# Last feed-forward phase: the quantised rows turned by DMA, the down product one tile later, the input chain half a tile earlier

## The chip, the cores and the metric

The program runs on one core of a Trainium2 chip. Its time is the device time of one execution in microseconds (us). Five engines work beside each other, each through its own list of instructions in order, and wait for each other through semaphores: PE multiplies matrices (TensorE), DVE (VectorE), ACT (ScalarE) and POOL (GpSimd) work on rows, and SP only issues DMA transfers.

## What is computed

Four layers follow each other on 2048 rows of 512 numbers (16 tiles of 128 rows): linear attention, a feed-forward layer, softmax attention, and a second feed-forward layer. Each adds its result to the rows. Only the last one, called phase d in the kernel, is touched:

```
def bit_linear(x, w, b):
    gamma_x = jnp.clip(jnp.max(jnp.abs(x), axis=-1, keepdims=True), 1e-05, None)
    scale_x = 127.0 / gamma_x
    x_dq = jnp.clip(jnp.round(x * scale_x), -128.0, 127.0) / scale_x
    x_ste = x + jax.lax.stop_gradient(x_dq - x)
    gamma_w = jnp.clip(jnp.mean(jnp.abs(w)), 1e-05, None)
    w_dq = jnp.clip(jnp.round(w / gamma_w), -1.0, 1.0) * gamma_w
    w_ste = w + jax.lax.stop_gradient(w_dq - w)
    return jnp.einsum('bsd,hd->bsh', x_ste, w_ste) + b
gate = jax.nn.silu(bit_linear(x, gate_w, gate_b))
val = bit_linear(x, val_w, val_b)
return bit_linear(gate * val, out_w, out_b)
...
x = x + _L1_ffn_ref(_layernorm(x, axis=-1), ...)
```

The rows have 512 columns, the hidden layer has 2048. The weights are one of -1, 0 and 1 (times one scale), and the rows are rounded to whole numbers within 127, so both go into the products as bf16.

## The kernel before

Phase d runs over n = 0 to 16. Tile n has a front (n below 16) and, in the same turn, the middle of tile n-1. The weights lie in SBUF. The order of the work is that of the code: each engine has a function `tile` that issues its share of a turn, and nothing else reorders it.

The **input chain** of a tile: SP loads the rows (x_ln, one buffer); DVE takes mean and variance (`x_moments`), POOL the inverse root (`rstd_of`), DVE normalises (xn), takes the largest absolute value of each row, its step and its inverse (`x_scale`), ACT multiplies and rounds by adding a large constant (xq_f) and subtracts it into bf16 (xq); PE turns the four 128x128 blocks into PSUM and ACT copies them to xqT (`evict_xT`). It runs two tiles ahead.

The **front**: PE makes gate and up products of each half of the hidden columns (`products`, 8 matmuls of 128x512 for each of the four: gate 0, up 0, gate 1, up 1), each into its own PSUM area of two banks. DVE adds the bias and scales (`gate_up_biased`, d_gate and d_up), ACT applies silu, POOL multiplies both into d_h, DVE takes the maximum of each half (`h_max_of`) and makes step and inverse (h_top, h_step, h_inv), ACT scales and adds the constant in place in d_h (L1024), POOL subtracts it into hq (L1080). In the turn after, PE turns the 16 blocks of hq (`hq_T`) into area 0, ACT copies them to hqT in two pieces of 8 blocks (L989, L1012), and PE makes the **down product** (`down`, 16 matmuls) into one bank of area 2. DVE turns it into y = product x scale + x_res (L1173), where POOL has added the bias to x_res (L1074), and SP stores it to the output.

The phase begins inside the last turn of the attention: first and second input chain, and the loads of the weights, are issued there.

Of the kernel before, what the change touches and what calls it, by code (L numbers as in the profile page):

```python
# [720 lines left out]
def ffn_program(nc, d, t, width, biased, ternary, src, dst, w_scale, area, ident=None, up_free=None):  # L725


    HC = width // P
# [30 lines left out]
    if not biased:  # L759
        hq, hqT, gate, h = hidden_buffers()  # L760
        x_res = t.sb("x_res", [P, D])
        y_stats, y_moments, y_var, y_rstd = t.sb("y_stats", [P, 6]), t.sb("y_moments", [P, 2]), t.sb("y_var", [P, 1]), t.sb("y_rstd", [P, 1])
        yn = t.sb("yn", [P, D])
        y, ynT = t.sb("y", [P, D]), t.sb("ynT", [P, KC, P])

    full = t.sems("full", "xqT ynT gate up hqT_lo hqT y")
    done = t.sems("done", "xqT ynT gate up hqT_lo hqT_hi y")
# [15 lines left out]
    y_ps = y_T if biased else area[1][:, 0:D]  # L783
# [21 lines left out]
    def sync(sp):  # L805
# [47 lines left out]
    def tensor(pe):  # L853
# [16 lines left out]
        def first_half():  # L870

            pe.wait_ge(done["xqT"], 1)
            for half_no, w, a, name in ((0, w_up, 1, "up"), (0, w_gate, 0, "gate"), (1, w_up, 1, "up")):
                if half_no == 0:
                    pe.wait_ge(loaded[name], 16)
                products(half_no, w, a).then_inc(full[name], 1)

        def products(half_no, w, a):
            for q in range(2):
                col = half_no * H2 + q * Q4  # L880
                for c in range(KC):
                    mm = pe.matmul(area[2 * half_no + a][:, q * 512:q * 512 + Q4], xqT[:, c, :],  # L882
                                   w[:, c, col:col + Q4], start=(c == 0), stop=(c == KC - 1))
            return mm

        def front_and_transposes(n, k):
            front, mid, late, next_x, _ = parts(k)
            if front:
# [3 lines left out]
                for half_no in range(2):  # L892
                    for w, a, name in ((w_gate, 0, "gate"), (w_up, 1, "up")):
# [14 lines left out]
                        products(half_no, w, a).then_inc(full[name], 1)  # L908
# [16 lines left out]
            if late:  # L925
# [38 lines left out]
    def scalar(act):  # L964
# [6 lines left out]
        def quantise_x(n, k):  # L971
# [4 lines left out]
            if biased:  # L976
                act.wait_ge(ln["xq_f"], n + 1)
                if k > 0:
                    act.wait_ge(full["xqT"], n)
                act.activation(xq[:, :], xq_f[:, :], ACT.Identity, bias=minus_magic).then_inc(ln["xq"], 1)  # L980
        def evict_xT(n):
            act.wait_ge(full["xqT"], n + 1)
            act.copy(flat(xqT), x_area(n)[:, 0:D]).then_inc(done["xqT"], 1)
# [45 lines left out]
    def gpsimd(pool):  # L1029
# [6 lines left out]
        def rstd_of(chain, mom, v, r, n):  # L1036
# [3 lines left out]
            pool.tensor_tensor(r[:, :], v[:, :], half, ALU.pow).then_inc(chain["rstd"], 1)  # L1040

        def round_x(n, k):
# [3 lines left out]
            if k > 0:  # L1046
# [41 lines left out]
    def vector(dve):  # L1088
# [11 lines left out]
        def x_moments(n):  # L1100
            dve.wait_ge(loaded["x"], 16 * (n + 1))
            moments_of(ln, stats, moments, x_ln, n + 1)

        def x_scale(n, k):

            if k > 0:
                dve.wait_ge(ln["xq_f"], n)
            normalise(ln, xn, x_ln, moments, rstd, n + 1)
# [30 lines left out]
        def gated(n, half_no, k):  # L1139
# [3 lines left out]
            if half_no == 0 and k > 0:  # L1143
# [961 lines left out]
```

## Time and profile before

| | us |
|---|---|
| median of 3 runs | 1755.67 (1752.79 to 1757.34) |
| the profiled execution | 1753.26 |
| its span, first to last instruction | 1751.5 |
| first gate eviction of phase d, tile 0 | 1543.79 |
| gate eviction of tile 15 | 1727.70 |
| last y eviction | 1746.83 |

In the 40 slices PE is 80 to 90% busy or more nearly everywhere. Phase d is the last eighth or so: there POOL, which is below 70% busy before, stands at 80% and DVE at 90%, beside PE. All times in a timeline are counted from the start of the span. A start plus a duration of one row need not be the start of the next: instructions on one engine overlap by some tens of ns, and a matmul's end is modelled.

### The profile page before, as it was taken

How to read it: one execution, taken by the hardware profiler on the slowest of the kernel's cores; microseconds unless marked ns; L12 is line 12 of the kernel's file. 1: busy time of each engine (PE TensorE's matmuls, PEld its weight loads, DVE VectorE, ACT ScalarE, POOL GpSimd, SP SyncE). 2: the span in 40 equal slices, each digit the busy share in tenths (PEclk: the TensorE clock that was granted, in tenths of full speed). 3: DMA queues.
4: the chain of work that ended last, by engine and by line, in shares of the span. 5: the costliest groups of instructions: out<-in, count | busy, mean ns of one | idle time of the engine just before them, and what ended most of it. 6: DMA issues, size and time to landing. Idle time of an engine off the chain costs nothing.

```text
span 1751.5 us, 29464 instructions
## 1 busy us (share of the span) xinstructions
PE 1670.3 (95%) x9988; PEld 1352.9 (77%) x9988; DVE 1283.5 (73%) x2805; ACT 1043.4 (60%) x2094; POOL 835.9 (48%) x870
## 2 busy tenths in 40 slices
PE   7999999899888999999999999999999999889997
PEld 6999999655456888988889888888888888744443
DVE  4333666488677687797878878778787777789996
ACT  4654555366566566675656656656576565556665
POOL 1111111255466546365453644635546354358886
PEclk9999999899998999999999999999999999899999
DMA  8754666522443211214212123131223311232121
GB/s 291 280 233 188 239 248 259 212 90 96 141 135 137 85 61 53 92 49 152 66 61 84 49 86 133 49 97 48 74 71 121 97 48 64 87 132 73 55 73 43
DMA packets 94082, 203.67 MB, mean 116 GB/s; under 512 B 8336, under 2 KB 42128, under 8 KB 89616
## 3 DMA queue, kind: packets, MB, share of 16 engines
q1 hardware_dynamic: 93968, 202.22, 33.0%
q8 instruction: 64, 1.05, 0.3%
q14 instruction: 50, 0.41, 0.1%
HBM read 157.23 MB, written 44.96 MB: 115 GB/s over the span
## 4 chain that ended last, share of the span: by engine, by line
PE 52%; DVE 7%; POOL 6%; issue 3%; ACT 1%; DVEq 0%; POOLq 0%
PE c_A L65 17%; PE c_D L65 8%; PE c_C L65 5%; PE c_B L65 5%; PE c_B L1468 3%; POOL d_h L1067 2%; PE c_C L1468 2%; PE c_C L1459 2%; PE c_D L1459 2%; PE d_ps L882 2%; PE c_A L1459 2%; PE c_B L1459 1%; DVE d_up L1136 1%; POOL d_x_res L1074 1%; DVE d_gate L1133 1%
## 5 line engine op out<-in xcount | busy, mean ns | idle before, releaser
L1635 ACT ACTIVATE c_probs<-c_probs,c_n_bias,c_q_scale 128x384 f32<-128x384 f32 (+1 forms) x256 | 192.5, 754 | 173.8 <-DVE c_n_bias L1903 172.0
L1774 POOL TENSOR_TENSOR c_k_sse<-c_k_ss,c_consts 128x2 f32<-128x2 f32 x64 | 12.5, 195 | 444.1 <-DVE c_k_ss L1858 444.0
L1914 DVE TENSOR_SCALAR c_probs<-c_probs,c_p_inv 128x384 f32<-128x384 f32 (+1 forms) x256 | 104.7, 452 | 4.6
L65 PE MATMUL c_D<-c_wq_hi,c_xnT_hi 128*128 128x512 f32 x256 | 105.8, 413 | 0.0
L65 PE MATMUL c_D<-c_wq_hi,c_xnT_lo 128*128 128x512 f32 x256 | 100.5, 392 | 0.0
L65 PE MATMUL c_D<-c_wq_lo,c_xnT_hi 128*128 128x512 f32 x256 | 99.8, 390 | 0.0
L1854 DVE TENSOR_TENSOR c_oT_lo<-c_A,c_oT_hi 128x512 fp32r<-128x512 f32 x64 | 44.2, 691 | 73.6 <-ACT c_oT_hi L1649 73.4
L65 PE MATMUL c_A<-c_probsT_hi,c_v_hi 128*128 128x512 f32 x224 | 89.5, 399 | 0.0
L65 PE MATMUL c_A<-c_probsT_lo,c_v_hi 128*128 128x512 f32 x224 | 89.0, 397 | 0.0
L65 PE MATMUL c_A<-c_probsT_hi,c_v_lo 128*128 128x512 f32 x224 | 88.9, 397 | 0.0
L1762 POOL TENSOR_TENSOR c_q_rows<-c_q_a,c_q_b 128x512 f32<-128x512 f32 x64 | 82.9, 1295 | 6.9 <-POOL c_q_b L1758 3.8
L1877 DVE TENSOR_SCALAR c_k_rows<-c_k_a,c_k_rms 128x128 f32<-128x128 f32 x64 | 84.3, 1356 | 0.0
L1756 POOL TENSOR_TENSOR c_q_a<-c_q_raw,c_q_cos 128x512 f32<-128x512 f32 x64 | 82.8, 1293 | 1.6 <-ACT c_q_raw L1596 1.5
L1067 POOL TENSOR_TENSOR d_h<-d_gate,d_up 128x1024 f32<-128x1024 f32 x32 | 75.4, 2360 | 13.2 <-DVE d_up L1136 8.9
L1744 POOL TENSOR_TENSOR c_ctxT_lo<-c_raw_ctx,c_ctxT_hi 128x1024 fp32r<-128x1024 f32 x32 | 76.1, 2378 | 0.3
L1608 ACT ACTIVATE c_sq<-c_q_raw 128x128 f32<-128x128 f32 x256 | 76.0, 305 | 0.1
L548 POOL TENSOR_TENSOR a_ctxT_lo<-a_ctx_raw,a_ctxT_hi 128x1024 fp32r<-128x1024 f32 x8 | 18.8, 2353 | 119.0 <-ACT a_ctxT_hi L445 119.0
L65 PE MATMUL c_A<-c_wkv_hi,c_xnT_hi 128*128 128x256 f32 x256 | 72.6, 284 | 1.2 <-DVE c_s_max L1896 1.2
L65 PE MATMUL c_A<-c_wkv_ctx_hi,c_ctxT_hi 128*128 128x256 f32 x256 | 72.5, 283 | 0.0
L65 PE MATMUL c_A<-c_wkv_hi,c_xnT_lo 128*128 128x256 f32 x256 | 72.4, 283 | 0.0
L65 PE MATMUL c_A<-c_wkv_ctx_lo,c_ctxT_hi 128*128 128x256 f32 x256 | 72.4, 283 | 0.0
L65 PE MATMUL c_A<-c_wkv_ctx_hi,c_ctxT_lo 128*128 128x256 f32 x256 | 72.4, 283 | 0.0
(301 smaller groups left out, 5866.9 us busy)
## 6 DMA issues: line engine op xcount, KB each, us to landing
a_ffn_raw<-in_ffn_w SPq DMA_DIRECT2D x8, 3072.0 KB, 17.2
a_ffn_raw<-in_ffn_w SPq DMA_DIRECT2D x8, 2496.0 KB, 10.7
c_raw_xn<-xnT SPq DMA_DIRECT2D x64, 256.0 KB, 3.3
c_raw_ctx<-in_ctxT SPq DMA_DIRECT2D x32, 512.0 KB, 4.8
c_x_res<-xw SPq DMA_DIRECT2D x32, 512.0 KB, 3.7
xw<-c_y SPq DMA_DIRECT2D x32, 512.0 KB, 3.2
ffn_ternary<-a_ffn_out SPq DMA_DIRECT2D x4, 1536.0 KB, 15.2
ffn_ternary<-a_ffn_out SPq DMA_DIRECT2D x4, 1248.0 KB, 8.1
```

The lines of the kernel that those rows point to most:

```text
L65: mm = pe.matmul(out, a, b, start=(k == 0), stop=(k == n - 1))
L1067: pool.tensor_tensor(hid(h, half_no), hid(gate, half_no), hid(up, half_no), ALU.mult).then_inc(hs["prod"], 1)
L1459: mm = pe.matmul(out, qT[x][:, h, tt * P:tt * P + P], keysT[z][:, 0:kb, :].rearrange("p k c -> p (k c)"), start=(k == 0), stop=(k == 2))
L1468: mm = pe.transpose(t_area[u][:, o:o + P], probs[:, u, j, k * P:k * P + P], ident[:, :])
L1608: ins = act.activation(sq[:, cols], q_raw[:, tt, cols], ACT.Square, scale=float(HD1) ** -0.5, accum_out=q_ss[:, tt, h:h + 1])
L1635: ins = act.activation(probs[:, u, j, 0:kb * P], probs[:, u, j, 0:kb * P], ACT.Exp, bias=n_bias[:, u, j:j + 1], scale=q_scale[:, u // 2, h ...
L1744: pool.tensor_tensor(flat(ctxT[1]), flat(raw_ctx), f32(flat(ctxT[0])), ALU.subtract).then_inc(done["ctx"], 1)
L1756: pool.tensor_tensor(q_a[:, :, :], rows, cos_w, ALU.mult)
L1762: pool.tensor_tensor(q_rows[:, tt, :], q_a[:, :, :].rearrange("p a b -> p (a b)"), q_b[:, :, :].rearrange("p a b -> p (a b)"), ALU.add).th ...
L1854: dve.tensor_tensor(dst_pair[1], ps_ap, f32(dst_pair[0]), ALU.subtract).then_inc(out_sem, 1)
L1877: ins = dve.tensor_scalar(k_rows[:, TB + tt, :], k_a[:, tt, :], k_rms[:, 0, tt:tt + 1], None, ALU.mult)
L1914: ins = dve.tensor_scalar(row, row, p_inv[:, u, j:j + 1], None, ALU.mult)
```

## The change

In phase d only:

- **Transposes by DMA.** The blocks of xq (from tile 1 on) and of hq (up to tile 14) are turned by `dma_start_transpose` from SBUF to SBUF: one for xq, two of 8 blocks each for hq, all issued by SP. The transposes on PE and ACT's copies out of PSUM go, but for xq of tile 0 and hq of tile 15. xqT has two buffers, hqT has one.
- **The down product a turn later.** That of tile n-2 stands in turn n, between the up product of half 0 and the gate product of half 1. Its result lies in the second bank of area 3, where the up product of half 1 goes: so it waits until up 1 of tile n-1 is evicted, and up 1 of tile n waits until y of tile n-2 is made. DVE makes that y after the eviction of up 0.
- **The input chain.** The normalisation moves from DVE to ACT (x * rstd + nbias, after the silu of half 0), and POOL makes nbias, one more instruction. The moments of tile n+3 stand at the end of DVE's turn n (those of tile 2 in turn 0, after up 0), and the maximum, step and inverse of tile n+2 between DVE's maxima of the two halves of h. SP loads x_ln of tile n+3 in turn n.
- **Rounding of h.** POOL subtracts the constant for half 0 alone, ACT for half 1.
- SP's turn is: store y of tile n-2, load x_res of tile n-1, load x_ln of tile n+3, turn xq of tile n+2, turn the two halves of hq of tile n.

```diff
+        def turn_x(n):
+            sp.wait_ge(ln["xq"], n + 1)
+            if n > 1:
+                sp.wait_ge(full["up"], 2 * (n - 1))
+            sp.dma_start_transpose(xqT_of(n)[:, :, :], xq[:, :]).then_inc(turned["x"], 16)
+
+        def turn_hq(n):
+            if n > 0:
+                sp.wait_ge(full["y"], n)
+            sp.wait_ge(hs["hq"], n + 1)
+            sp.dma_start_transpose(hqT[:, 0:LO, :], hq[:, 0:LO * P]).then_inc(turned["lo"], 16)
+            sp.wait_ge(hs["hq1"], n + 1)
+            sp.dma_start_transpose(hqT[:, LO:HC, :], hq[:, LO * P:width]).then_inc(turned["hi"], 16)
...
-    y_ps = y_T if biased else area[1][:, 0:D]
+    y_ps = area[3][:, D:2 * D] if skew else y_T if biased else area[1][:, 0:D]
...
+        def crossbar_front(n, k):
+            front, mid, late, _, _ = parts(k)
+            if front:
+                if n > 0:
+                    pe.wait_ge(turned["x"], 16 * n)
+                else:
+                    pe.wait_ge(done["xqT"], 1)
+                for half_no in range(2):
+                    for w, a, name in ((w_gate, 0, "gate"), (w_up, 1, "up")):
...
+                        if n > 0:
+                            pe.wait_ge(done[name], 2 * n - 1 + half_no)
+                        if skew and n > 1 and (half_no, a) == (1, 1):
+                            pe.wait_ge(done["y"], n - 1)
...
+                        products(half_no, w, a, xqT_of(n)).then_inc(full[name], 1)
+                    if skew and half_no == 0 and n > 1:
+                        pe.wait_ge(done["up"], 2 * n)
+                        last_product(n - 2)
```

ACT's turn, from the silu of half 0, and POOL's, from the rounding of h:

```diff
+                    if skew and prep and half_no == (0 if n else 1):
+                        normalise_x(n + 2)
...
+            if skew and prep:
+                quantise_x(n + 2, 2)
...
+                act.wait_ge(hs["inv"], n + 1)
+                for half_no in range(2):
+                    act.activation(hid(h, half_no), hid(h, half_no), ACT.Identity, bias=magic, scale=h_inv[:, :]).then_inc(hs["hq_f"], 1)
+                if not (skew and n == NT - 1):
+                    act.wait_ge(hs["hq_f"], 2 * n + 2)
+                    if n > 0:
+                        act.wait_ge(turned["hi"], 16 * n)
+                    act.activation(hid(hq, 1), hid(h, 1), ACT.Identity, bias=minus_magic).then_inc(hs["hq1"], 1)
...
+            if front and not (skew and n == NT - 1):
+                pool.wait_ge(hs["hq_f"], 2 * n + 1)
+                if n > 0:
+                    pool.wait_ge(turned["lo"], 16 * n)
+                    pool.wait_ge(turned["hi"], 16 * n)
+                pool.tensor_tensor(hid(hq, 0), hid(h, 0), magic.unsqueeze(2).broadcast_to([P, 2, Q4]),
+                                   ALU.subtract).then_inc(hs["hq"], 1)
+            if skew and n + 3 < NT:
+                rstd_of(ln, moments, var, rstd, n + 4)
...
+        def skewed_tile(n):
+            front, _, _, next_x, prep = parts(n)
+            if front:
+                gate_up_biased(n, 0, n)
+            if n == 0:
+                x_moments(2)
+            if n > 1:
+                y_row(n - 2)
+            if n > 0:
+                dequant_h(n - 1, n > 1)
...
+            gate_up_biased(n, 1, n)
+            h_max_of(n, 0)
+            if next_x:
...
+                dequant_x(n + 1)
+            if prep:
+                x_scale(n + 2, 2)
+            h_max_of(n, 1)
+            h_chain(n)
+            if n + 3 < NT:
+                x_moments(n + 3)
```

DVE, one turn in the middle of the phase, before (d_gate and d_up are the evictions, d_h_max the two maxima of h, d_stats the moments of the rows two tiles ahead):

```order
L1133 SCALAR_TENSOR_TENSOR d_gate<-d_ps,d_x_dq,d_gate_b 128x1024
L1136 SCALAR_TENSOR_TENSOR d_up<-d_ps,d_x_dq,d_up_b 128x1024
L1150 TENSOR_REDUCE d_h_max<-d_h 128x1
L1090 BN_STATS d_stats<-d_x_ln 128x6
L1092 MEMSET d_consts 128x1
L1093 BN_AGGR d_stats<-d_stats 128x2
L1150 TENSOR_REDUCE d_h_max<-d_h 128x1
L1200 TENSOR_SCALAR d_h_top<-d_h_max 128x1
L1204 TENSOR_SCALAR d_h_step<-d_h_top 128x1
L1208 RECIPROCAL d_h_inv<-d_h_step 128x1
L1173 SCALAR_TENSOR_TENSOR d_y<-d_ps,d_h_dq,d_x_res 128x512
```

The same stretch of DVE now, from up 0 to the chain of h:

```order
L1391 SCALAR_TENSOR_TENSOR d_up<-d_ps,d_x_dq,d_up_b 128x1024
L1448 SCALAR_TENSOR_TENSOR d_y<-d_ps,d_h_dq,d_x_res 128x512
L1529 TENSOR_SCALAR d_h_dq<-d_h_step,w_scale 128x1
L1388 SCALAR_TENSOR_TENSOR d_gate<-d_ps,d_x_dq,d_gate_b 128x1024
L1391 SCALAR_TENSOR_TENSOR d_up<-d_ps,d_x_dq,d_up_b 128x1024
L1407 TENSOR_REDUCE d_h_max<-d_h 128x1
L1374 TENSOR_SCALAR d_x_dq<-w_scale,d_x_step 128x2
L1365 TENSOR_REDUCE d_x_max<-d_xn 128x1
L1369 TENSOR_SCALAR d_x_step<-d_x_max 128x1
L1371 RECIPROCAL d_x_inv<-d_x_step 128x1
L1407 TENSOR_REDUCE d_h_max<-d_h 128x1
```

The y row moved from behind the chain of h to between the evictions of the halves, and the row maximum of the input stands between the two maxima of h, where the moments stood; DVE's normalisation is gone from its turn.

PE, one turn before (d_xq and d_hq are turned by products with the identity):

```order
L863 MATMUL d_ps<-d_ident_b,d_hq 128x128 x8
L882 MATMUL d_ps<-d_w_up,d_xqT 128x512 x8
L863 MATMUL d_ps<-d_ident_b,d_hq 128x128 x8
L858 MATMUL d_ps<-d_ident_b,d_xq 128x128 x4
L950 MATMUL d_ps<-d_w_down,d_hqT 128x512 x16
```

and PE now, a whole turn:

```order
L952 MATMUL d_ps<-d_w_gate,d_xqT 128x512 x8
L952 MATMUL d_ps<-d_w_up,d_xqT 128x512 x8
L1010 MATMUL d_ps<-d_w_down,d_hqT 128x512 x16
L952 MATMUL d_ps<-d_w_gate,d_xqT 128x512 x8
L952 MATMUL d_ps<-d_w_up,d_xqT 128x512 x8
```

The 20 transposes are gone and the down product stands in the middle of the four others. SP's turn now has three transposes behind its loads:

```order
L884 DMA out<-d_y 128x512
L887 DMA d_x_res<-xw 128x512
L854 DMA d_x_ln<-xw 128x512
L861 DMA_TRANSPOSE d_xqT<-d_xq 128x4x128
L868 DMA_TRANSPOSE d_hqT<-d_hq 128x8x128
L870 DMA_TRANSPOSE d_hqT<-d_hq 128x8x128
```

Before it had a store and two loads; each of the next turn's three now stands behind the transposes of hq.

## Rows read from the trace of the kernel before

**Rows 1.** Windows: length, busy and count of each engine, PE clock, DMA.

```profile
1618.47:1630.80 12.33, 11.64 (x70) 5.75 (x69) 11.21 (x21) 8.20 (x9) 10.70 (x8) 1.00 0.20 63
1540.00:1560.00 20.00, 16.57 (x85) 8.12 (x84) 16.16 (x26) 10.81 (x12) 9.34 (x7) 1.00 0.44 165
```

**Rows 2.** Timeline of DVE, one turn: start, duration, line, what, idle before.

```profile
1618.47 1.28 DVE L1133 SCALAR_TENSOR_TENSOR d_gate<-d_ps,d_x_dq,d_gate_b 128x1024 f32<-128x1024 f32 x1
...
1620.87 1.27 DVE L1133 SCALAR_TENSOR_TENSOR d_gate<-d_ps,d_x_dq,d_gate_b 128x1024 f32<-128x1024 f32 x1
1622.28 1.28 DVE L1136 SCALAR_TENSOR_TENSOR d_up<-d_ps,d_x_dq,d_up_b 128x1024 f32<-128x1024 f32 x1
1623.59 1.22 DVE L1150 TENSOR_REDUCE d_h_max<-d_h 128x1 f32<-128x1024 f32 x1
1624.73 0.68 DVE L1090 BATCH_NORM_STATS2 d_stats<-d_x_ln 128x6 f32<-128x512 f32 x1
...
1626.09 1.22 DVE L1150 TENSOR_REDUCE d_h_max<-d_h 128x1 f32<-128x1024 f32 x1 [0.46 <-POOL d_h L1067]
...
1627.79 0.16 DVE L1208 RECIPROCAL d_h_inv<-d_h_step 128x1 f32<-128x1 f32 x1
1628.16 0.75 DVE L1173 SCALAR_TENSOR_TENSOR d_y<-d_ps,d_h_dq,d_x_res 128x512 f32<-128x512 f32 x1 [0.21 <-POOL d_x_res L1074]
...
1629.20 0.54 DVE L1097 TENSOR_SCALAR d_xn<-d_x_ln,d_stats,d_rstd 128x512 f32<-128x512 f32 x1
1629.78 0.69 DVE L1110 TENSOR_REDUCE d_x_max<-d_xn 128x1 f32<-128x512 f32 x1
...
1630.80 1.28 DVE L1133 SCALAR_TENSOR_TENSOR d_gate<-d_ps,d_x_dq,d_gate_b 128x1024 f32<-128x1024 f32 x1
```

**Rows 3.** Timeline of PE, the same turn.

```profile
1619.91 0.61 PE L863 MATMUL d_ps<-d_ident_b,d_hq 128*128 128x128 bf16 x8 [0.69 <-DVE d_gate L1133]
1620.35 1.89 PE L882 MATMUL d_ps<-d_w_up,d_xqT 128*128 128x512 bf16 x8
...
1622.75 3.62 PE L950 MATMUL d_ps<-d_w_down,d_hqT 128*128 128x512 bf16 x16
```

**Rows 4.** The chain that ended last, the same turn: start, length, what.

```profile
1623.71 2.35 POOL d_h L1067
```

**Rows 5.** Timeline of POOL, the same turn.

```profile
1626.01 0.20 POOL L1038 TENSOR_TENSOR d_var<-d_stats,d_consts 128x1 f32<-128x1 f32 x1
1626.29 0.55 POOL L1040 TENSOR_TENSOR d_rstd<-d_var,d_consts 128x1 f32<-128x1 f32 x1
...
1629.30 4.04 POOL L1080 TENSOR_TENSOR d_hq<-d_h,d_consts 128x1024 bf16<-128x1024 f32 x2 [1.24 <-ACT d_h L1024]
```

**Rows 6.** Timeline of ACT, the same turn.

```profile
1627.98 2.37 ACT L1024 ACTIVATE d_h<-d_h,d_consts,d_h_inv 128x1024 f32<-128x1024 f32 x2 [3.36 <-DVE d_h_inv L1208]
1630.89 0.81 ACT L975 ACTIVATE d_xq_f<-d_xn,d_consts,d_x_inv 128x512 f32<-128x512 f32 x1 [0.53 <-DVE d_x_inv L1116]
```

**Rows 7.** DMA issues, 1600 to 1700 us: count, KB each, us to landing.

```profile
out<-d_y SPq DMA_DIRECT2D x8, 256.0 KB, 2.1
...
d_x_ln<-xw SPq DMA_DIRECT2D x8, 256.0 KB, 3.1
```

**Rows 8.** Page, DMA queue: packets, MB, share of 16 engines' span.

```profile
q1 hardware_dynamic: 93968, 202.22, 33.0%
```

**Rows 9.** Timelines of DVE and SP's queue, turn 0.

```profile
1547.13 1.28 DVE L1133 SCALAR_TENSOR_TENSOR d_gate<-d_ps,d_x_dq,d_gate_b 128x1024 f32<-128x1024 f32 x1 [0.44 <-PE d_ps L882]
...
1546.72 0.34 SPq L838 DMA_DIRECT2D d_x_ln<-xw  x1
```

**Rows 10.** Timeline of DVE, the last turns.

```profile
1727.70 1.28 DVE L1133 SCALAR_TENSOR_TENSOR d_gate<-d_ps,d_x_dq,d_gate_b 128x1024 f32<-128x1024 f32 x1
...
1736.48 1.22 DVE L1150 TENSOR_REDUCE d_h_max<-d_h 128x1 f32<-128x1024 f32 x1 [1.09 <-POOL d_h L1067]
...
1746.83 0.75 DVE L1173 SCALAR_TENSOR_TENSOR d_y<-d_ps,d_h_dq,d_x_res 128x512 f32<-128x512 f32 x1 [5.36 <-PE d_ps L950]
```

More of the change, by code:

```diff
@@ L749, in ffn_program @@
     half, eps, magic, minus_magic, carrier = (consts[:, i:i + 1] for i in range(5))
-    x_ln, xn, xq_f = (t.sb(n, [P, D]) for n in ("x_ln", "xn", "xq_f"))
+    x_ln, xn = (t.sb(n, [P, D]) for n in ("x_ln", "xn"))
+    xq_f = xn if crossbar else t.sb("xq_f", [P, D])
     xq = t.sb("xq", [P, D], BF16)
-    xqT = t.sb("xqT", [P, KC, P], BF16)
+    xqTs = [t.sb(f"xqT{i}", [P, KC, P], BF16) for i in range(1 + crossbar)]
+    nbias = t.sb("nbias", [P, 1]) if crossbar else None
     stats_moments = t.sb("stats", [P, 8])
@@ L793, in run @@
             for n in range(NT + 1):
+                tile(n, n)
+            return
+        if crossbar:
+            for n in range(B_LOOP_END):
                 tile(n, n)
@@ new lines, in last_product @@
+        def last_product(row):
+            if row == 0:
+                pe.wait_ge(loaded["down"], 16)
+            if skew and row == NT - 1:
+                pe.wait_ge(done["hqT_lo"], 1)
+            else:
+                pe.wait_ge(turned["lo"], 16 * (row + 1))
+            for c in range(HC):
+                if c == LO:
+                    if skew and row == NT - 1:
+                        pe.wait_ge(done["hqT_hi"], 1)
+                    else:
+                        pe.wait_ge(turned["hi"], 16 * (row + 1))
+                mm = pe.matmul(y_ps, hqT[:, c, :], w_down[:, c, :], start=(c == 0), stop=(c == HC - 1))
+            mm.then_inc(full["y"], 1)
@@ L982, in evict_xT, with normalise_x, normalise_y @@
             act.wait_ge(full["xqT"], n + 1)
-            act.copy(flat(xqT), x_area(n)[:, 0:D]).then_inc(done["xqT"], 1)
+            act.copy(flat(xqT_of(n)), x_area(n)[:, 0:D]).then_inc(done["xqT"], 1)
+        def normalise_x(n):
+            act.wait_ge(ln["nb"], n + 1)
+            act.wait_ge(ln["xq"], n)
+            act.activation(xn[:, :], x_ln[:, :], ACT.Identity, bias=nbias[:, :], scale=rstd[:, :]).then_inc(ln["xn"], 1)
+        def normalise_y(row):
+            act.wait_ge(lny["nb"], row + 1)
+            if row > 0:
+                act.wait_ge(full["ynT"], row)
+            act.activation(yn[:, :], y[:, :], ACT.Identity, bias=y_nbias[:, :], scale=y_rstd[:, :]).then_inc(lny["yn"], 1)
@@ L1106, in x_scale @@
             if k > 0:
-                dve.wait_ge(ln["xq_f"], n)
-            normalise(ln, xn, x_ln, moments, rstd, n + 1)
+                dve.wait_ge(ln["xq" if crossbar else "xq_f"], n)
+            if not crossbar or k < 2:
+                normalise(ln, xn, x_ln, moments, rstd, n + 1)
             dve.wait_ge(ln["xn"], n + 1)
@@ L1177, in y_of_last, with y_row @@
                     moments_of(lny, y_stats, y_moments, y, n)
+        def y_row(row):
+            dve.wait_ge(full["y"], row + 1)
+            if biased:
+                dve.wait_ge(res_ready, row + 1)
+            else:
+                dve.wait_ge(loaded["res"], 16 * (row + 1))
+            dve.wait_ge(hs["dq"], row + 1)
+            if row > 0:
+                dve.wait_ge(stored, 16 * row)
+                if not biased:
+                    dve.wait_ge(lny["yn"], row)
+            dve.scalar_tensor_tensor(out=y[:, :], in0=y_ps, scalar=h_dq[:, :], in1=x_res[:, :],
+                                     op0=ALU.mult, op1=ALU.add).then_inc(done["y"], 1)
```

247 lines of the change are left out of this document (228 added, 19 removed).

## The prediction

> **What bounds the kernel now.** I read the windows by turn first, then the timelines of the engines over one turn, then the chain. The windows say that phase d repeats every 12.33 us and that nobody is full: PE is busy 11.64, DVE 11.21, POOL 10.70, ACT 8.20, at PE clock 1.00 [rows 1]. So a loop over engines sets the pace, and the reader should follow it through the timelines. DVE evicts gate 0 at 1618.47, ready at 1619.75; 0.16 us later PE turns half of hq into that area and then makes up 1, from 1620.35 [rows 3]; DVE evicts that product at 1622.28, 1.93 after its start, having idled some 0.2 [rows 2]; POOL multiplies from 1623.71, that is 1.43 after the eviction's start, for 2.35 [rows 4]; DVE, idle 0.46, takes the second maximum at 1626.09, 3.81 after the start of the up eviction; then 1.70 to h_inv, y at 1628.16 (0.21 idle behind POOL's residual), normalisation and x maximum, and the next gate at 1630.80 [rows 2]. DVE's own work is 12.33 less 0.88 of idle, 11.45. DVE is the spine; PE's transposes cost only where they stand in that loop.
>
> **The change part by part, as one turn of DVE.** Let gate 0's eviction start at T = 0. Steps are distances between starts in rows 2.
> - gate 0 and up 0: 2.40 (1620.87 less 1618.47).
> - y of tile n-2 at 2.40: 0.75 long; y and the small h_dq take 0.90, so gate 1 is at 3.30. (y to d_xn was 1.04 with both small scales; 0.12 of it moves behind the first maximum.)
> - up 1: its area holds the down product until y is read, so this is the new wait. y ends at 3.15, PE starts at 3.31 (the 0.16 above) and DVE can evict 1.93 later, at 5.24. It could itself be there at 4.50: 0.74 idle, where 0.2 was.
> - first maximum of h at 6.44, x scale at 7.57, x maximum at 7.69, 1.02 for it, step and inverse (1629.78 to 1630.80), so ready at 8.71.
> - second maximum: 5.24 + 3.81 = 9.05, if POOL is free: 0.34 idle where 0.46 was. This is where the moved maximum pays: 1.02 instead of nothing is done inside POOL's product.
> - h_inv at 10.75 (1.70 on), moments at 10.86, 0.91 less some overlap for them: next turn at **11.75**.
>
> So DVE sheds 0.58 for the normalisation (1629.20 to 1629.78) and 0.21 of waiting for the residual, and pays back some 0.2 in waits elsewhere: 12.33 becomes 11.75, 0.58 less.
>
> Does all else keep this pace? PE: rows 3 give 1.73 for eight matmuls of a product (16 of the down product 3.45), so 4 x 1.73 + 3.45 = 10.36. It makes gate 0 and up 0 of the next turn from 5.04 to 8.50, the down product to 11.95, gate 1 to 13.68, and then waits until T = 15.06. Gate 1 may be 1.2 us late and y 2. ACT: h rounding starts 0.19 after h_inv, at 10.94, for 2.37 [rows 6]; half 1's subtraction, valued as half of that, 1.2, ends at 14.5, so silu 0 of the next turn comes at its T + 2.8 instead of +1.3. The normalisation, valued as xq_f of the same shape, 0.81 [rows 6], ends near 4.5, 3.2 us before DVE wants it. The PSUM copies that go had no one waiting here. POOL: half 0's subtraction 12.26 to 14.28 (half of 4.04), then variance, root (0.55) and nbias [rows 5]. nbias is not in the trace; nearest are the root's 0.55 above and the variance's 0.20 below, and I take 0.25, near the variance since both are plain arithmetic. The first product of the next turn then starts at its T + 3.75 and ends at 6.1, the second may start at 6.67, and the first maximum wants the first at 6.44. So 0.3 us of cover is left: at the 0.55 end nothing is lost. The residual's addition has gone off the path, since it has from 9.02 to 12.26.
>
> DMA transposes are not in this trace. Each half of hq is 256 KB, xq 128 KB. As plain copies of that size they land 2.1 to 3.1 us after issue [rows 7]; that is the nearest row and what I take, with 2.1 as the low end. For the high end: 33.0% of 16 engines over 1751.5 us for 93968 packets is 98 ns a packet [rows 8]; if every 256-byte row of a 128x128 block cost one, half of hq costs 1024 x 98 ns / 16 = 6.3 us and a turn's transposes 15.7. The cover: hq of tile n is ready at T' + 2.6 of the next turn, and its down product starts at T' + 8.5 and may be 1.2 late. So 7 us hide the first half, and half 1 has 1.7 more. Tighter is what is queued behind them on SP: store, x_res, x_ln. The x_ln load waits for xn (4.5) and needs 3.1, and the moments want it at 10.86. So the two halves may hold the queue until 7.7, 5.1 us together; beyond that each us costs a us per turn.
>
> **The ends.** Turn 0 pays. Moments of tile 2 now stand ahead of gate 1's eviction, but their load is issued at 1546.72 [rows 9], since it waits for the last store of the attention, and lands near 1549.5. Gate 1, at 1547.13 before, comes at 1550.4; POOL, which must make that root and nbias first, starts its products at 1551.7, not 1546.8, and the second maximum comes at 1556.45: turn 1 starts at 1559.15. Turn 1 has no y and takes 11.2 (POOL's products end at T + 8.5, then 2.7): 1570.35. Then eleven turns of 11.75, and two of 10.86 (13 has no moments, 14 neither these nor an x maximum): turn 15 starts at 1570.35 + 129.25 + 21.72 = 1721.3, before at 1727.70: 6.4 earlier. In the last turn the second maximum comes at 9.05 where it came at 8.78, and 10.35 later is the last y [rows 10]: 0.3 back. The down product of tile 14 runs while PE waits for h, 6.7 to 10.2.
>
> **Sum:** -6.1 us. On the profiled 1753.26 that is 1747.2; that execution was 2.4 under the median of 1755.67, on which it is **1749.5**, 0.35% faster. A change under 0.3%, 5.3 us, can't be told from none here.
>
> **The rivals.**
> 1. *The transposes hold the queue (slower).* Between plain copies and 98 ns a row the price is open. At 7 us for the two halves the x_ln load lands 1.9 late in each turn, 14 x 1.9 = 27 us over my 1749.5: 1776. At 12.6 it is 7.5 late: 1854. It decides from 5.1 us on, and turns the gain into a loss from 5.6. For it: a strange access, three more DMAs in a queue that had three. Against: transfers use 0.20 of the DMA time in a turn [rows 1]. The Trainium skill ("VectorE: DVE Perf Modes", The three transpose paths) speaks against the change: it puts a 128x128 bf16 block at 1309 ns by DMA and 390 ns on TensorE. If that added up over 20 blocks it would be an estimated 26 us a turn, near 1950. But the Trainium skill also says ("Advanced Engine Details and Errata", X-Bar Transpose (TRN2)) that transposing DMAs are as fast as regular ones, by which my sum stands. No row decides; rows 7 show that most of a 256 KB copy's 2 to 3 us can be latency, which a single block would pay too.
> 2. *The cover on POOL and ACT is thinner than counted.* The subtraction on ACT, nbias or silu 0 come 0.7 later than valued instead of within 0.3; the first product is then late, and both maxima with it, by 0.4 in each of 13 turns: 5 us, 1754.5, no change. For it: four new hand-overs in a row. Against: each is priced by a row of the same shape.
> 3. *PE's clock falls*, since PE is busy 10.4 of 11.75 instead of 11.6 of 12.3. At half clock PE needs 20.7 a turn, 9 x 14 = 126 us more, 1875. Against: in 1540 to 1560 PE was busy 16.57 of 20 at clock 1.00 [rows 1].
>
> **How the numbers follow.** My forecast 0.65, its own range 1744 to 1755 (nbias, the landing in turn 0, 0.2 us a turn either way); rival 1 0.18, rival 2 0.14, rival 3 0.03. Range: 1743 to 1768, which takes in rival 2 and the near part of rival 1. Faster by over 0.3% (below 1750.4): 0.65 of my case and little else, 0.45. Same: the rest of my case, rival 2 and a sliver of rival 1, 0.34. Slower: rivals 1 and 3, 0.21.
>
> **What the profile would show.** Right: 11.7 to 11.8 us between gate 0 evictions; DVE idle 0.7 before up 1, released by PE, and 0.3 before the second maximum, released by POOL; PE idle 1.4 before up 1; POOL near 9.2 busy a turn; no DVE wait for x_ln but one of over 2 us in turn 0. Wrong: DVE idle ahead of the moments, released by a DMA (rival 1), or PE ahead of the down product; a first maximum that waits for POOL (rival 2); a granted clock below 1 in mid-phase (rival 3). A turn of 12.3 would say that the loop through y and up 1 gives back all that the normalisation saved.

## The result, and the profile after

The kernel became slightly slower, not faster: 1760.83 us, median of 11 runs (1759.01 to 1764.62), beside 1754.66 before (11 runs, 1750.54 to 1758.02). The ratio is 1.0039, 95% interval 1.0030 to 1.0048: 6.2 us more, where 6.1 less was forecast. The profiled execution took 1759.01 us, its span is 1757.2. Every number on the spans below stands against 1753.26 and 1751.5 of before.

The profile page's line of busy time, after:

```profile
PE 1657.7 (94%) x9688; PEld 1336.5 (76%) x9688; DVE 1290.3 (73%) x2791; ACT 1035.9 (59%) x2078; POOL 808.3 (46%) x871
```

No share of 1757 us tells what went wrong. The turn does. This is one turn by windows (length, busy of PE, PEld, DVE, ACT and POOL, PE clock, DMA share, GB/s), the one that answers to the first row of [rows 1]:

```profile
1622.53:1635.00 12.47, 10.51 (x50) 4.63 (x48) 11.59 (x19) 7.77 (x9) 8.84 (x7) 1.00 0.47 117
```

The turn is 12.47 us, against 12.33 before and 11.75 forecast. PE, ACT and POOL have shed work, at 10.5, 7.8 and 8.8 busy. DVE has not: 11.59 with its normalisation gone, against 11.21 with it. So the first reading is that DVE itself does more, not that it waits more. Its timeline (start, duration, line, what, idle before and who ended it), the same turn:

```profile
1622.53 1.28 DVE L1388 SCALAR_TENSOR_TENSOR d_gate<-d_ps,d_x_dq,d_gate_b 128x1024 f32<-128x1024 f32 x1
...
1624.93 0.74 DVE L1448 SCALAR_TENSOR_TENSOR d_y<-d_ps,d_h_dq,d_x_res 128x512 f32<-128x512 f32 x1
...
1625.83 1.27 DVE L1388 SCALAR_TENSOR_TENSOR d_gate<-d_ps,d_x_dq,d_gate_b 128x1024 f32<-128x1024 f32 x1
1627.74 1.28 DVE L1391 SCALAR_TENSOR_TENSOR d_up<-d_ps,d_x_dq,d_up_b 128x1024 f32<-128x1024 f32 x1 [0.63 <-PE d_ps L952]
1628.94 1.21 DVE L1407 TENSOR_REDUCE d_h_max<-d_h 128x1 f32<-128x1024 f32 x1
1630.07 1.46 DVE L1374 TENSOR_SCALAR d_x_dq<-w_scale,d_x_step 128x2 f32<-128x2 f32 x1
1631.44 0.67 DVE L1365 TENSOR_REDUCE d_x_max<-d_xn 128x1 f32<-128x512 f32 x1
...
1632.41 1.20 DVE L1407 TENSOR_REDUCE d_h_max<-d_h 128x1 f32<-128x1024 f32 x1
...
1634.16 0.69 DVE L1342 BATCH_NORM_STATS2 d_stats<-d_x_ln 128x6 f32<-128x512 f32 x1
...
1635.00 1.28 DVE L1388 SCALAR_TENSOR_TENSOR d_gate<-d_ps,d_x_dq,d_gate_b 128x1024 f32<-128x1024 f32 x1
```

Here the reader is to look for a duration that doesn't fit its shape. d_x_dq multiplies two numbers per row and lasts 1.46 us, longer than a pass over 128x1024. In the kernel before, the same instruction is short. The trace by tile (count, min/median/max ns, first and last start) shows it, first before, then after:

```profile
L1119 DVE TENSOR_SCALAR d_x_dq<-w_scale,d_x_step x16: 207/219/222, 1534.0 to 1727.4; 128x2 f32<-128x2 f32 x16
```

```profile
L1374 DVE TENSOR_SCALAR d_x_dq<-w_scale,d_x_step x16: 210/1458/1465, 1534.0 to 1729.9; 128x2 f32<-128x2 f32 x16
```

And POOL's timeline, the same turn, shows what ends at the same moment:

```profile
1625.25 0.55 POOL L1249 TENSOR_TENSOR d_rstd<-d_var,d_consts 128x1 f32<-128x1 f32 x1
1625.90 0.26 POOL L1253 TENSOR_SCALAR d_nbias<-d_stats,d_rstd 128x1 f32<-128x1 f32 x1
1626.40 2.36 POOL L1281 TENSOR_TENSOR d_h<-d_gate,d_up 128x1024 f32<-128x1024 f32 x1 [0.23 <-ACT d_gate L1153]
1629.15 2.35 POOL L1281 TENSOR_TENSOR d_h<-d_gate,d_up 128x1024 f32<-128x1024 f32 x1 [0.39 <-issue]
```

The second product runs from 1629.15 to 1631.50. d_x_dq starts inside it, at 1630.07, and ends at 1631.53. Before, it stood ahead of POOL's rounding of h, which began at 1629.30 [rows 5]; DVE's timeline of the kernel before has it so:

```profile
1629.08 0.22 DVE L1119 TENSOR_SCALAR d_x_dq<-w_scale,d_x_step 128x2 f32<-128x2 f32 x1
```

So there was a suspect: this instruction can't proceed while POOL works on SBUF, and its new place puts it there in every turn. No view lists it as a wait; the page of the profile names it only in the chain that ended last, with 1% of the span.

The rest of the forecast's table was near. From gate 0's eviction: y +2.40 (2.40 forecast), gate 1 +3.30 (3.30), up 1 +5.21 after 0.63 of idle (5.24, 0.74), first maximum +6.41 (6.44), d_x_dq +7.54 (7.57). Only then x maximum +8.91 (7.69) and second maximum +9.88 (9.05).

The DMAs, issues between 1600 and 1700 us (count, KB each, median us to landing), to be read beside [rows 7], and SP's queue in the turn (start, time on the queue):

```profile
out<-d_y SPq DMA_DIRECT2D x8, 256.0 KB, 2.4
d_x_res<-xw SPq DMA_DIRECT2D x8, 256.0 KB, 3.4
d_x_ln<-xw SPq DMA_DIRECT2D x8, 256.0 KB, 3.6
d_hqT<-d_hq SPq DMA_TRANSPOSE x16, 3.2
d_xqT<-d_xq SPq DMA_TRANSPOSE x8, 2.4
...
1625.10 1.23 SPq L868 DMA_TRANSPOSE d_hqT<-d_hq  x1
1626.38 1.34 SPq L870 DMA_TRANSPOSE d_hqT<-d_hq  x1
1627.77 0.57 SPq L884 DMA_DIRECT2D out<-d_y  x1
1628.39 0.45 SPq L887 DMA_DIRECT2D d_x_res<-xw  x1
1628.88 0.46 SPq L854 DMA_DIRECT2D d_x_ln<-xw  x1
```

A transposed half lands in 3.2 us, just above the 2.1 to 3.1 of the plain copies, and far from the 6.3 of one packet time a row.

### The profile page after: what moved, and what is told of

Same layout as the page of the kernel before. It is cut to its first block, busy times and chain, and to the rows that moved or that the text cites. A ratio compares the mean times of both kernels' runs of the same rounds, so it can differ in the third digit from the quotient of the medians.

```text
span 1757.2 us, 28955 instructions
## 1 busy us (share of the span) xinstructions
PE 1657.7 (94%) x9688; PEld 1336.5 (76%) x9688; DVE 1290.3 (73%) x2791; ACT 1035.9 (59%) x2078; POOL 808.3 (46%) x871
## 4 chain that ended last, share of the span: by engine, by line
PE 51%; DVE 11%; issue 5%; POOL 3%; ACT 1%; DMA 0%; DVEq 0%; POOLq 0%
PE c_A L65 16%; PE c_D L65 8%; PE c_C L65 5%; PE c_B L65 5%; PE c_B L1819 3%; PE c_C L1819 2%; DVE d_up L1391 2%; PE c_C L1810 2%; PE c_D L1810 2%; PE d_ps L952 2%; PE c_A L1810 2%; PE c_B L1810 1%; DVE d_x_dq L1374 1%; DVE d_h_max L1407 1%; PE c_C L1800 1%
## 5 line engine op out<-in xcount | busy, mean ns | idle before, releaser
L2125 POOL TENSOR_TENSOR c_k_sse<-c_k_ss,c_consts 128x2 f32<-128x2 f32 x64 | 12.5, 195 | 444.4 <-DVE c_k_ss L2209 444.2
L952 PE MATMUL d_ps<-d_w_up,d_xqT 128*128 128x512 bf16 x256 | 62.4, 388 | 27.0 <-DVE d_y L1448 27.0
```

## The experiments

Each ran beside the kernel before on the same chip; ratios are against that. "Turn" is the distance of two gate 0 evictions in mid-phase.

**1. d_x_dq as two instructions of one column.** The kernel after, with nothing moved:

```diff
-            dve.tensor_scalar(x_dq[:, :], w_scale[:, 0:2], x_step[:, :], None, ALU.mult).then_inc(ln["dq"], 1)
...
+            dve.tensor_scalar(x_dq[:, 0:1], w_scale[:, 0:1], x_step[:, :], None, ALU.mult)
+            dve.tensor_scalar(x_dq[:, 1:2], w_scale[:, 1:2], x_step[:, :], None, ALU.mult).then_inc(ln["dq"], 1)
```

> The changed kernel with DVE's scale d_x_dq of the next tile (128x2 numbers) made as two instructions of 128x1, in the same place. Port theory: the 128x2 form can't run while POOL works on its product of 128x1024, so it lasts until that ends (1.46 us, end within 0.01 of the product's end in most turns); 128x1 forms at the same place don't wait. Then each lasts about 0.2, the turn falls from 12.47 to 11.85, and the time from 1760.8 to about 1751. Rival A, a dependency: the instruction waits for something else that it reads or overwrites (evictions of up 1, the old step). Then the first of the two lasts as long as before and the time stays 1761. Rival B, the stall hides another wait: it goes, but the second maximum then waits for POOL until the same moment; turn 12.4, 1760.

Measured: 1748.32 us against 1754.32, ratio 0.9967 (0.9955 to 0.9979). DVE's timeline:

```profile
1623.11 1.21 DVE L1411 TENSOR_REDUCE d_h_max<-d_h 128x1 f32<-128x1024 f32 x1
1624.24 0.20 DVE L1377 TENSOR_SCALAR d_x_dq<-w_scale,d_x_step 128x1 f32<-128x1 f32 x1
1624.36 0.20 DVE L1378 TENSOR_SCALAR d_x_dq<-w_scale,d_x_step 128x1 f32<-128x1 f32 x1
1624.48 0.68 DVE L1365 TENSOR_REDUCE d_x_max<-d_xn 128x1 f32<-128x512 f32 x1
...
1625.71 1.22 DVE L1411 TENSOR_REDUCE d_h_max<-d_h 128x1 f32<-128x1024 f32 x1 [0.17 <-POOL d_h L1281]
```

Both stand inside the product that POOL began at 1623.33, and take 0.20 each, begun 0.12 apart. The turn is 11.62, and the second maximum now waits for POOL, as the forecast had it. The same place with another shape doesn't wait. One instruction more makes the kernel 12.5 us faster than the change as it was (1760.83 to 1748.32, each against nearly the same before).

**2. d_x_dq unchanged in shape, moved to the end of DVE's turn**, behind the moments and outside POOL's products; its input has two buffers for that.

```diff
...
-            if next_x:
-                dve.wait_ge(done["gate"], 2 * n + 2)
-                dve.wait_ge(done["up"], 2 * n + 2)
-                dequant_x(n + 1)
             if prep:
                 x_scale(n + 2, 2)
...
             if n + 3 < NT:
                 x_moments(n + 3)
+            if next_x:
+                dve.wait_ge(done["gate"], 2 * n + 2)
+                dve.wait_ge(done["up"], 2 * n + 2)
+                dequant_x(n + 1)
```

> The changed kernel with the same 128x2 instruction, unsplit, moved to the end of DVE's turn, behind the moments, where POOL has no long instruction (a second step buffer makes this possible). Port theory: 0.2 us there, turn 11.75 to 11.85, time about 1750.5. If the instruction is slow by itself in this kernel, or waits for the last evictions, it costs 1.4 there as well and the time is 1761 or more.

Measured: 1751.64 against 1754.32, 0.9980 (0.9971 to 0.9989); the turn is 11.85. DVE's timeline:

```profile
1628.56 1.22 DVE L1412 TENSOR_REDUCE d_h_max<-d_h 128x1 f32<-128x1024 f32 x1 [0.41 <-POOL d_h L1285]
...
1631.16 0.21 DVE L1379 TENSOR_SCALAR d_x_dq<-w_scale,d_x_step 128x2 f32<-128x2 f32 x1
```

0.21 again. Of its 16 executions one is long, 1.06 in turn 14, where it begins at 1724.77, 0.23 into POOL's residual (1724.54 to 1725.80). It costs 0.23 a turn more than experiment 1, because at the end of the turn it is on the path, while the two small ones fill a wait for POOL. With 1, this says: shape and place together make the 1.46, neither alone.

**3. The kernel before, with only d_x_dq moved behind its first maximum of h**, that is, under POOL's second product, as the change has it.

```diff
             h_max_of(n, 0)
+            if biased and next_x:
+                dve.wait_ge(done["up"], 2 * n + 2)
+                dequant_x(n + 1)
...
-            if next_x:
+            if next_x and not biased:
```

> The kernel before with nothing changed but the place of d_x_dq (128x2) in the last phase: from behind the chain of h to right behind the first maximum of h, where POOL multiplies. Port theory: it starts at 1624.7 in the turn shown, lasts to the product's end at 1626.06, the moments and second maximum follow 0.9 to 1.0 later than before; 0.87 a turn over 14 turns: 1754.7 becomes 1767. If the stall needs something of the changed kernel (DMA transposes beside it, the normalisation on ACT), the time stays 1754.7 and the instruction lasts 0.2.

Measured: 1795.46 against 1754.32, 1.0232 (1.0218 to 1.0245). The sign was as expected, the size more than three times as large, 41 us instead of 12. DVE's timeline, and as its last row POOL's rounding of h:

```profile
1625.77 1.39 DVE L1119 TENSOR_SCALAR d_x_dq<-w_scale,d_x_step 128x2 f32<-128x2 f32 x1
...
1630.20 0.75 DVE L1173 SCALAR_TENSOR_TENSOR d_y<-d_ps,d_h_dq,d_x_res 128x512 f32<-128x512 f32 x1 [0.48 <-POOL d_x_res L1074]
...
1631.11 2.13 DVE L1097 TENSOR_SCALAR d_xn<-d_x_ln,d_stats,d_rstd 128x512 f32<-128x512 f32 x1
...
1631.07 3.93 POOL L1080 TENSOR_TENSOR d_hq<-d_h,d_consts 128x1024 bf16<-128x1024 f32 x2 [0.96 <-ACT d_h L1024]
```

The row to watch beside d_x_dq is d_xn: 2.13 where it was 0.54 [rows 2]. Before, it began at 1629.20, 0.10 ahead of POOL's rounding at 1629.30 [rows 2, 5]. Here y waits 0.48 for POOL's residual instead of 0.21, d_xn begins 0.04 after the rounding, and ends at 1633.24, 0.28 after the first of the two roundings, which takes 1.89 of the 3.93, to 1632.96. So the kernel before won a race by 0.10 us in each turn, and a delay of an instruction with two numbers per row lost it. When DVE wins, POOL is the one that lasts longer. The trace of the kernel before, by tile, has POOL's roundings of h:

```profile
L1080 POOL TENSOR_TENSOR d_hq<-d_h,d_consts x30: 1887/1894/2192, 1555.9 to 1729.7; 128x1024 bf16<-128x1024 f32 x30
```

In mid-phase the first of each pair, which finds d_xn running, lasts 2.19, as at 1629.30, and the second 1.89. Turns are 14.7 and 16.0 by turns; in the longer ones PE's clock falls too (0.89 over 1634.30 to 1650.30, where DVE waits 1.39 for up 1), which the expectation had not named.

**4. The same move in the kernel before, with one-column instructions.**

> The kernel before with d_x_dq at the place where it cost 41 us (behind the first maximum of h), but as two instructions of 128x1. Port theory: they last 0.2 each, the moments start 0.24 later and still end before POOL's product, the normalisation behind y starts 0.1 earlier than in the kernel before and so stays ahead of POOL's rounding of h: 1754 to 1755, no change. If the 41 us came from the place itself (the moments later, the root on POOL later), most of it stays: over 1780.

Measured: 1757.54 against 1754.67, 1.0015 (1.0005 to 1.0025). DVE's timeline:

```profile
1623.98 0.20 DVE L1122 TENSOR_SCALAR d_x_dq<-w_scale,d_x_step 128x1 f32<-128x1 f32 x1
1624.10 0.20 DVE L1123 TENSOR_SCALAR d_x_dq<-w_scale,d_x_step 128x1 f32<-128x1 f32 x1
...
1628.32 0.54 DVE L1097 TENSOR_SCALAR d_xn<-d_x_ln,d_stats,d_rstd 128x512 f32<-128x512 f32 x1
```

38 of the 41 us are gone, d_xn is 0.54 again (POOL's rounding begins at 1628.55) and the turn is 12.19, 0.13 shorter than before. The median still shows 2.9 us over before. In the profiled execution phase d takes 2.4 more than before, from the first gate eviction to the last y, and three turns are longer. In turn 12 the race is lost once:

```profile
1701.81 2.06 DVE L1097 TENSOR_SCALAR d_xn<-d_x_ln,d_stats,d_rstd 128x512 f32<-128x512 f32 x1
```

POOL's rounding had begun at 1701.69, and the turn is 14.06. Turn 13, behind it, is 13.43 at a granted clock of 0.87, and turn 1 is 14.08 at 0.88, where it was 12.93 at 1.00. What made y, and with it d_xn, some 0.35 late in turn 12 stays open.

**5. d_x_dq as a product of two tensors in SBUF**, 128x2, with the scalar spread over both columns, in the place that the change gives it.

```diff
...
+                dve.tensor_tensor(x_dq[:, :], w_scale[:, 0:2], x_step[:, :].broadcast_to([P, 2]), ALU.mult).then_inc(ln["dq"], 1)
```

> The changed kernel, d_x_dq in its place and unsplit (128x2), but as a product of two SBUF tensors (w_scale and the step, broadcast) instead of tensor by one scalar per row. If what waits for POOL is only the form with one tensor source that DVE can read at double width, this one lasts 0.2: turn 11.7, 1749. If any DVE instruction that needs a second read of SBUF waits, as the Trainium skill states for two SBUF inputs (SBUF — State Buffer, SBUF: two separate sides), it lasts 1.46 and the time stays 1761.

Measured: 1761.74 against 1755.15, 1.0043 (1.0026 to 1.0060). The instruction by tile:

```profile
L1375 DVE TENSOR_TENSOR d_x_dq<-w_scale,d_x_step x16: 144/1458/1465, 1533.6 to 1731.2; 128x2 f32<-128x2 f32 x16
```

Alone it takes 0.14, the shortest of all forms; beside the product 1.46, to the nanosecond the median of the form it replaces. So two kinds of instruction wait for POOL: one with two inputs in SBUF, and one with a single input and two columns.

The Trainium skill ("SBUF — State Buffer", SBUF: two separate sides) describes this: DVE and GpSimd share a port pair that is "an **exclusive lock**, not a bandwidth split", which a DVE instruction in a mode that uses both ports must hold, and one with two SBUF inputs too when GpSimd's instruction reads SBUF, as POOL's product does. Whoever comes second is blocked for the whole instruction. The Trainium skill ("VectorE: DVE Perf Modes", What auto-detection actually checks) gives the mode to a single source and a destination in SBUF whose outermost non-unit dimensions are both even or equal. The traces agree: 128x2 and 128x512 waited. 128x1, which has no such dimension, did not, and neither did the evictions and the maxima, whose durations beside POOL's products (1.28, 1.21) are those of [rows 2], nor y, 0.74 beside POOL's rounding in experiment 9. Two numbers per row are an even row like any other, and here it cost seven times the instruction's own duration.

**6. The normalisation back on DVE** (experiment 1 with x_scale normalising on DVE as before, now behind the first maximum, inside POOL's product): how much would a big instruction of that kind lose?

> The kernel with the split scale, and the normalisation (128x512) back on DVE, in front of the x maximum, inside POOL's product; ACT loses it. Port theory: it can't start before the product ends at 9.0 from the turn's start and ends at 9.6; x maximum and scale to 10.6, second maximum to 11.9. The x_ln load waits for it and lands at 13.3, moments to 14.2: turn 14.2 instead of 11.62, 13 x 2.6 = 34 us, 1782. If only 128x2 instructions are struck, it costs its 0.58 and what the later load adds: 1756 to 1762.

Measured: 1771.38 against 1755.15, 1.0097 (1.0080 to 1.0114). DVE and POOL, one turn:

```profile
1634.80 0.20 DVE L1376 TENSOR_SCALAR d_x_dq<-w_scale,d_x_step 128x1 f32<-128x1 f32 x1
1634.92 1.48 DVE L1347 TENSOR_SCALAR d_xn<-d_x_ln,d_stats,d_rstd 128x512 f32<-128x512 f32 x1
...
1633.77 2.35 POOL L1279 TENSOR_TENSOR d_h<-d_gate,d_up 128x1024 f32<-128x1024 f32 x1 [0.39 <-issue]
```

d_xn is 1.48, to 1636.40, 0.28 after the product's end at 1636.12: blocked until then, and finished soon after. The turn is 12.87. Five of turns 2 to 13 are longer, 13.6 to 14.3: there the granted clock is 0.87 or 0.88 and DVE waits up to 2.01 for up 1. The expected 14.2 in all turns was too much: no moments wait for the x_ln load. So ACT's share in the change is sound: it takes off DVE an instruction that POOL can block and for which this place in DVE's turn costs 1.25 a turn.

**7. Experiment 1 with a second transpose of half 0 in each turn**, into a tile that nobody reads: how near is SP's queue to its end?

```diff
+            sp.dma_start_transpose(hqT2[:, 0:LO, :], hq[:, 0:LO * P]).then_inc(turned["lo"], 16)
```

> The kernel with the split scale, and one more DMA transpose a turn: half 0 of hq is also turned into a buffer that nobody reads, ahead of the real one; its consumers wait for both. Measures what is left of the cover over the transposes. It holds SP's queue 1.25 us. The x_ln load behind it was in time by a hair, late by 0.2 to 0.5 in some turns of the split kernel: then the moments wait about 1 us a turn, the turn is 12.6 and the time 1760. If there is slack on the queue, 1748 to 1750.

Measured: 1755.56 against 1755.15, 1.0002 (0.9991 to 1.0013), 0.4 us over before where experiment 1 is 6.0 under: 6.4 us for the extra transpose. Waits of DVE from 1560 to 1725 us (total, times, longest), first experiment 1, then this one:

```profile
DVE d_stats L1342 <- DMA d_x_ln<-xw: 0.5, 1, 0.5
```

```profile
DVE d_stats L1344 <- DMA d_x_ln<-xw: 7.1, 7, 2.2
```

One transpose more brings 7.1 us of waits for the rows, spread over seven turns. With the change's own three the cover is all but used: in experiment 1 one turn waits 0.51. The change itself has no such wait; its turn is 0.85 longer, which gives the load more time.

**8. The head of the phase.** Experiment 1, and in turn 0 the moments of tile 2 behind the evictions and the first maximum, so that they don't hold gate 1 back.

> As the split one, and in turn 0 the moments of tile 2 stand behind the first maximum of h instead of ahead of gate 1's eviction, POOL makes the root and nbias behind its two products, and the chain of h of tile 0 goes ahead of the x scale. My reckoning: gate 1 of tile 0 is back at 1547.1, but the x_ln load of tile 3 now lands near 1557.5, so turn 1 starts 1 to 1.5 us earlier than in the split one, not 2.7: about 1750. If the turn-0 stall of 2.7 us counts in full, 1748.5; if it is hidden, 1751.5 as without.

Measured: 1747.48 against 1754.32, 0.9961 (0.9948 to 0.9975). Turn 1 begins 1.3 us earlier than in experiment 1 (1557.38, 1558.67), but turn 3 begins 0.4 later (1582.22, 1581.84): turn 2 took 13.65 at a granted clock of 0.75, against 11.97 at 1.00. The medians differ by 0.8 us, inside both intervals. So the gain in turn 0 shows in the trace and is lost again in turn 2; whether it would stay without the lower clock no run shows.

**9. A version that fills the waits.** Experiment 1; two buffers for x_ln; the moments of tile n+3 into DVE's 0.6 of idle ahead of up 1; ACT's rounding of half 1 behind the silu of the next half 0, and its normalisation behind that of half 1; POOL's root and nbias behind its products; the hq transposes of tile n-1 in SP's turn n, behind the store and the load of x_res. The rows of tile 2 are loaded before the phase begins.

```diff
...
+            if skew and 1 <= n < NT:
+                turn_hq(n - 1)
+            if skew and n + 4 < NT:
+                load_x(n + 4)
...
+            if skew and half_no == 1 and 1 <= n and n + 3 < NT:
+                x_moments(n + 3)
...
```

> A version meant to beat both: the split scale, a second x_ln buffer (loads run one tile further ahead, that of tile 2 before the phase starts), the moments of tile n+3 in DVE's wait ahead of the eviction of up 1 (0.63 us idle there), ACT's silu 0 ahead of its rounding of half 1, POOL's root and nbias behind the two products, SP's store and x_res load ahead of the transposes of hq. By the starts measured in the split kernel: up 1 evicted at 5.4 instead of 5.2 from the turn's start, second maximum at 9.2, next turn at 11.0 instead of 11.62. 11 turns x 0.6 and 2 us in turns 0 and 1: 1748.3 becomes 1739. If ACT or POOL is next in line (silu 0 behind the rounding of h), the turn is 11.3 and the time 1743. If the moments in the hole cost in full, 1748.

Measured: 1735.80 us (1733.85 to 1736.00) against 1755.15, 0.9890 (0.9874 to 0.9907): faster than before by 1.1%, than the change by 1.4%. Part of DVE's timeline:

```profile
1627.58 0.68 DVE L1363 BATCH_NORM_STATS2 d_stats<-d_x_ln 128x6 f32<-128x512 f32 x1
...
1628.40 1.25 DVE L1418 SCALAR_TENSOR_TENSOR d_up<-d_ps,d_x_dq,d_up_b 128x1024 f32<-128x1024 f32 x1
```

The turn is 10.89, DVE busy 10.46 of it. DVE idles for 0.18, behind POOL, where the change idled 0.63, and the 0.84 of the moments has left the end of the turn. That is 0.1 under the turn expected, and the time 3 us under the 1739. Turn 0 is 12.57 where experiment 1 had 15.97, for its rows are there in time. Several edits stand together here, and no run prices one of them alone.

## Why the prediction was wrong

**The step that failed** is in the list of DVE's turn: "0.12 of it moves behind the first maximum". It took d_x_dq at its duration in the old place and asked only where it stands in DVE's order, not what POOL does beside it. It measured 1.46, and pushed the second maximum from +9.05 to +9.88: 0.34 of idle was forecast there, so that 1.24 of extra time would be seen as 0.90; with up 1 and the x scale a little ahead of their forecast it was 0.83.

**What could have been read.** In phase d no instruction of DVE was stretched before; [rows 2] and [rows 5] show only that d_xn (0.54) began 0.10 before POOL's rounding. But the same trace has the stretch in the earlier phases. The first feed-forward layer runs the same line 1097, with the same shape, against POOL's work:

```profile
501.53 2.35 POOL L1780 TENSOR_TENSOR c_wkv_ctx_lo<-c_raw_wkv,c_wkv_ctx_hi 128x1024 fp32r<-128x1024 f32 x1
...
501.85 2.30 DVE L1097 TENSOR_SCALAR b_yn<-b_y,b_y_moments,b_y_rstd 128x512 f32<-128x512 f32 x1
```

2.30 for what takes 0.54 in [rows 2], with an end 0.27 behind POOL's. In the attention a scale of 128x128 (c_k_rows) lasts between 0.28 and 1.58, 1.34 in the median. Both are single-source instructions in SBUF, as d_x_dq is, and the rule cited in experiment 5 covers all three. The prediction read its rows from phase d alone and had no term for it.

The sum, by its own parts, forecast and measured in the profiled execution:

| | forecast | measured |
|---|---|---|
| start of turn 1 | 1559.15 | 1559.58 |
| turn 1 | 11.20 | 12.04 |
| turns 2 to 12 | 129.25 | 138.39 |
| turns 13 and 14 | 21.72 | 22.84 |
| start of turn 15 | 1721.3 | 1732.85 |
| from there to the last y | 19.40 | 19.74 |
| last y against 1746.83 | -6.1 | +5.8 |

Of the 11.9 us between the last row's two numbers, turns 1 to 14 have 11.1. How much is the lock's? Experiment 1 takes it away and leaves all else as it was. Its turns 1 to 14 take 162.23, where the forecast has 162.17 and the change 173.27: so the lock, with what follows from it, is 11.0 of the 11.1. By the medians it is the whole of the miss, 6.0 under before where 6.1 was forecast, but that last agreement is in part luck. In experiment 1 turn 0 took 15.97 where 15.36 was forecast, and from the start of turn 15 to the last y 20.18 where 19.40 was. These 1.4 us against the forecast are nearly made up by chance: phase d begins at 1542.70 in that execution, 1.09 earlier than in the kernel before. And its usual turn is 11.62, 0.13 under the forecast, while turns 2, 6 and 11 are 0.3 to 0.6 over that.

**Turn 0** was right in mechanism: the load of tile 2 held the moments until 1549.27 after 2.74 of idle, released by its DMA.

**Turn 2** held a second miss of about 1 us. Timeline of DVE, and the windows of turns 2 and 3, after:

```profile
1577.84 1.28 DVE L1391 SCALAR_TENSOR_TENSOR d_up<-d_ps,d_x_dq,d_up_b 128x1024 f32<-128x1024 f32 x1 [1.64 <-PE d_ps L952]
...
1571.62:1585.10 13.48, 10.20 (x40) 4.35 (x41) 11.59 (x19) 7.76 (x9) 8.78 (x7) 0.87 0.44 107
1585.10:1597.58 12.48, 11.20 (x53) 4.92 (x52) 11.60 (x20) 7.77 (x9) 8.80 (x7) 1.00 0.48 118
```

up 1 comes 1.0 later than in other turns, because PE's products were slow: eight took 2.90 instead of 1.89. The granted clock is 0.87 there, mostly its full level of 2.4 GHz and part of the turn at 1.2. PE had stood idle for 4.21 us before those products, waiting for y of tile 0, which DVE makes only in turn 2; in a later turn that wait is 1.96. It doesn't hang on the lock alone: in turn 2 of experiment 1 PE waits 3.21 and the clock stays at 1.00, but in that of experiment 2 it waits 2.76, in that of experiment 8 3.42, and the clock is 0.87 and 0.75. What decides between them these runs don't show. That is rival 3 in small, in the head and not in mid-phase, where it was looked for and is 1.00.

**Rival 1** (the transposes hold the queue) is off as stated: landings are 3.2 us, and no turn after the first waits for x_ln. But the price of a transpose is not its landing. It is its own time on the queue: 1.2 to 1.3 us for each transpose, 0.45 for a load. Two halves hold it 2.6, not the 5.1 from which the rival decides; experiment 7, with about 3.9, already waits in half of the turns. The forecast's cover was thus too generous by more than 1 us. That a transpose would land like a plain copy of its size, the part of the sum that rested on the nearest rows, held.

**Rival 2** (thinner cover on POOL and ACT) is off: nbias took 0.26 (0.25 taken), the first maximum waited for POOL in no turn from 2 to 13 (it waited 1.27 and 1.28 in turns 0 and 1, 0.57 and 0.56 in 14 and 15), and ACT's normalisation began at +3.7. **Y and up 1**: the idle before up 1 was forecast 0.74, and measured 0.63, released by PE. **The slower side** was held to be rivals 1 and 3 alone; the actual mechanism was neither of them. The range held 1760.83, in its upper part, for a reason that wasn't in it.

## What to carry to other kernels

Before an instruction is moved, read what POOL does beside its new place. In these traces a DVE scale or normalisation in SBUF of 2, 128 or 512 numbers per row, and a product of two tensors in SBUF, took as long as POOL's instruction beside it had left, and no view calls it a wait. Look for it with the view by tile, over the whole kernel and not in one turn: a median or a maximum far over the minimum for one shape. The cure may be a shape (one column), another engine, another place, or a start just ahead of POOL, which is a race that a small delay upstream loses.

## What the runs showed of the hardware that was not expected

- Two numbers per row are enough for the block: 0.21 us alone and 1.46 beside a product of POOL; two instructions of one column take 0.20 each in the same place. A 128x512 normalisation went from 0.54 to 2.13 by starting 0.04 after POOL instead of 0.10 before. The block works both ways: POOL's rounding that began while it ran lasted 2.19 instead of 1.89.
- Maxima, statistics and evictions from PSUM run at full pace beside POOL: 1.21 beside the second product and 1.28 inside the first in the change, and 0.68 for the statistics inside a product in experiment 9.
- A DMA transpose from SBUF to SBUF lands nearly as soon as a plain copy (3.2 and 2.4 to 3.6 us), but holds its issuing queue for 1.2 to 1.3 us, nearly three times a plain load's 0.45. One more of them a turn cost 6.4 us by the medians.
- In the 100 us from 1600 the queue moved 24704 packets, 21632 of them under 512 bytes. The DMA engines are busy 0.47 of the turn now, and were 0.20 [rows 1].
